# Reordering a fused decoder layer: first scores, value projections and one tile's remainder are put elsewhere in the engines' streams

## The diff under test

Four things are moved; no arithmetic is added but one exponential of a single column.

- The flag of the last tile is summed within the first value projection instead of the second, and VectorE puts the last mask on ahead of evacuating those values instead of behind.
- The first group's scores, with their maximum, subtraction and exponential, come ahead of the second half of the first query projection. The wait for the last weight units moves from the second scores to the first transposes, and ScalarE does a one-column exponential ahead of the first query evacuation.
- In the tiles with preparation of values, the value projections stand behind the scores of groups 3 and 5 and ahead of `earlier`; before, they ended groups 2 and 4. VectorE evacuates them behind the maximum and subtraction of those groups.
- The remainder of tile 5 (`rest` at u = 6) is spread: its norm and turn come later in u = 6, its router and its base matrix move into u = 7 behind the first scores, and the end of tile 5's expert output moves from group 0 to group 1.

```diff
--- before.py
+++ after.py
@@ -594,8 +594,10 @@
                     if t >= 2:
                         pool.wait_ge(sm["x3_done"], t - 1)
                     rstd_shift("v2_done", "r2_done", t)
+                    if u == LAST - 1:
+                        keys_out(LAST, 0)
                     base_residual(t)
-                if u + 1 < NT:
+                if u < LAST - 1:
                     keys_out(u + 1, 0)
 
             pool.wait_ge(sm["qx_done"], M * BT * NT)
@@ -818,7 +820,7 @@
                 pe.wait_ge(sm["cT_lo"], k + 1)
                 cols = slice((k % 2) * P, (k % 2 + 1) * P)
                 for c in range(KC):
-                    if k == 1 and c == 2:
+                    if k == 0 and c == 3:
                         flag_sum(NT - 1)
                     ins = mm3(bank[:, :], [v[:, c, cols] for v in (ctxT2 if k < 2 else pairT2)], [v[:, c, :] for v in wv2], c == 0, c == KC - 1)
                 ins.then_inc(sm["v_mm"], 1)
@@ -877,9 +879,6 @@
                     pe.wait_ge(sm["qx_done"], M)
                 if n >= 2:
                     pe.wait_ge(sm["sub_done"], n - 1)
-                if n == 1:
-                    for bank in (2, 3, 4, 5):
-                        pe.wait_ge(*evac_of(last_in(bank, NUNITS)))
                 for mp in range(2):
                     ins = mm(score_ps[g % 2][:, mp * 256:(mp + 1) * 256],
                              qx[:, c, b, 2 * mp:2 * mp + 2, :], kx[:, c, b, :, :], start=True, stop=True)
@@ -888,6 +887,9 @@
             def prob_turn(u, g):
                 n = 8 * u + g
                 pe.wait_ge(sm["exp_done"], n + 1)
+                if n == 0:
+                    for bank in (2, 3, 4, 5):
+                        pe.wait_ge(*evac_of(last_in(bank, NUNITS)))
                 if n >= 2:
                     pe.wait_ge(sm["pT_done"], n - 1)
                 for k4 in range(4):
@@ -982,8 +984,6 @@
             pe.wait_ge(sm["x1T_lo"], 2)
             project_turned(wq2, M1, (0, 1), "q_mm", firstT2)
             turn_units(BASE, REST[0])
-            pe.wait_ge(sm["y1_done"], NT)
-            project_turned(wq2, M0, (2, 3), "q_mm", firstT2)
             for u in range(NT):
                 t, w = u - 1, u - 2
                 rest, last = 0 <= t < LAST - 1, w >= 0
@@ -999,9 +999,17 @@
 
                 for g in range(8):
                     scores(u, g)
-
-                    if g == 0 and last:
+                    if u == 0 and g == 0:
+                        pe.wait_ge(sm["y1_done"], NT)
+                        project_turned(wq2, M0, (2, 3), "q_mm", firstT2)
+                    if g == (0 if u < LAST else 1) and last:
                         lora_turn(w)
+                    if u == LAST and g == 0:
+                        lora_router_in(w)
+                    if g == 3 and even:
+                        prepare(p, "v_a")
+                    if g == 5 and even:
+                        prepare(p, "v_b")
                     if g == 1 and odd:
                         prepare(p, "k_1")
                     if g == 2 and rest and odd:
@@ -1013,20 +1021,20 @@
                         if odd:
                             pe.wait_ge(sm["x1T_lo"], 2 * p + 2)
                         x2_turn(t)
-                    if g == 7 and rest:
+                    if g == 7 and rest and u < LAST - 1:
                         base_part(t, (0, 1))
                     earlier(g)
-                    if g == 5 and rest and not (even or odd):
+                    if g == 6 and rest and u == LAST - 1:
                         x2_turn(t)
+                    if g == 0 and u == LAST:
+                        base_part(w, (0, 1, 2, 3))
                     if g == 0 and even:
                         prepare(p, "ctx_a")
                         prepare(p, "ctx_b")
                     if g == 0 and odd:
                         prepare(p, "k_0")
-                    if g == 0 and last:
+                    if g == (0 if u < LAST else 1) and last:
                         lora_out(w)
-                    if g == 2 and even:
-                        prepare(p, "v_a")
                     if g == 2 and rest and not odd:
                         if even:
                             pe.wait_ge(sm["cT_lo"], 2 * p + 2)
@@ -1035,8 +1043,6 @@
                         attn_turn(t)
                     if g == 3 and rest and not odd:
                         attn_out(t)
-                    if g == 4 and even:
-                        prepare(p, "v_b")
                     if g == 1 and odd:
                         prepare(p, "x_a")
                     if g == 2 and odd:
@@ -1045,11 +1051,11 @@
                         prepare(p, "q_0")
                     if g == 5 and odd:
                         prepare(p, "q_1")
-                    if g == 6 and rest:
+                    if g == 6 and rest and u < LAST - 1:
                         if even:
                             pe.wait_ge(sm["vx_done"], 4 * (2 * p + 2))
                         lora_router_in(t)
-                    if g == 7 and rest:
+                    if g == 7 and rest and u < LAST - 1:
                         base_part(t, (2, 3))
 
             attn_turn(LAST - 1)
@@ -1233,9 +1239,11 @@
                 if c in (8, 10):
                     x1_hi((c - 8) // 2)
             act.wait_ge(sm["bias_done"], 1)
+            nc.scalar.activation(re[:, 0:1], half[:, 0:1], ACT.Exp)
             biased("q_mm", M1, bq_f, qb, "qx_done", "qb_done", 0, 0)
             first_queries((0, 1), "qx_early")
             units_hi(act, BASE)
+            exps(0, 0)
             biased("q_mm", M0, bq_f, qb, "qx_done", "qb_done", 0, 1)
             first_queries((2, 3), "qx_done")
             def hwT_evac(t):
@@ -1297,20 +1305,25 @@
                         pT_evac(u, 1)
                     if g == 3 and odd:
                         x1_hi(2 * p + 1)
-                    if g == 3 and last:
+                    if g == (3 if u < LAST else 5) and last:
                         norm3(w)
-                    if g == 4 and rest:
+                    if g == 4 and rest and u < LAST - 1:
                         norm2(t)
-                    if g == 5 and rest:
+                    if g == (5 if u < LAST - 1 else 7) and rest:
                         x2T_hi(t)
                         x2T_full(t)
-                    if g == 7 and rest:
+                    if g == 7 and rest and u < LAST - 1:
                         router_exp(t)
                     if n == 8 * NT - 1:
                         pT_evac(LAST, 6)
-                    exps(u, g)
+                    if n >= 1:
+                        exps(u, g)
+                    if u == LAST and g == 0:
+                        router_exp(w)
                     if 1 <= n and not (g == 2 and odd) and n < 8 * NT - 1:
                         pT_evac(*divmod(n - 1, 8))
+                    if u == LAST - 1 and g == 5:
+                        norm2(t)
                     if g == 1 and odd:
                         biased("k_mm", M0, bk_f, kb, "kx_done", "kb_done", p, 1)
                     if g == (2 if odd else 1):
@@ -1541,13 +1554,12 @@
                         units_lo(dve, WV)
                     search_second()
                     search_pick()
-                    if t + 1 == NT - 1:
-                        values_out(0, ps[:, 3, :])
-                    else:
+                    if t + 1 < NT - 1:
                         sum1(t)
                     apply_mask(t + 1)
                     if t + 1 == NT - 1:
                         sum1(t)
+                        values_out(0, ps[:, 3, :])
                         values_out(1, ps[:, 4, :])
                         h_lo(NT - 1)
                     norm1(t)
@@ -1678,6 +1690,8 @@
                 if c in (8, 10):
                     pair_lo((c - 8) // 2, M1, "x1T_done", "x1T_lo", firstT2)
             sum1(NT - 1)
+            row_max(0, 0)
+            less_max(0, 0)
             units_lo(dve, BASE)
             norm1(NT - 1)
             def base_sum(t):
@@ -1729,26 +1743,29 @@
                 for g in range(8):
                     n = 8 * u + g
 
-                    if g == 1 and last:
+                    if g == (1 if u < LAST else 2) and last:
                         base_sum(w)
-                    if g == 3 and even:
-                        values_out(2 * p)
                     if g == 2 and odd:
                         pair_lo(2 * p, M1, "x1T_done", "x1T_lo")
                         if rest:
                             aT_low(t)
-                    if g == 7 and rest:
+                    if g == 7 and rest and u < LAST - 1:
                         router_max(t)
-                    row_max(u, g)
-                    less_max(u, g)
-                    if g == 5 and even:
-                        values_out(2 * p + 1)
+                    if n >= 1:
+                        row_max(u, g)
+                        less_max(u, g)
+                    if g in (3, 5) and even:
```

(13 more changed lines are left out.)

## The program it belongs to

```python
s = silu(x @ w_gate.T)                       # 1376 columns
s[the 688 smallest |s| of a row] = 0
x = layernorm(x + (s * (x @ w_up.T)) @ w_down.T)

q, k, v = proj(x, Wq, bq), proj(ctx, Wk, bk), proj(ctx, Wv, bv)   # then the interference mix
scores = einsum('bhqdm,bhkdm->bhqkm', q, k) / sqrt(dk)
weights = softmax(scores, axis=3)
out = einsum('bhqkm,bhkdm->bhqdm', weights, v)
x = layernorm(x + out.reshape(b, s, dm) @ Wo.T + bo)

logits = x @ W_router.T                      # 8 experts, the best 2 kept
base = x @ W_base.T + b_base
x = layernorm(base + lora_out)
```

## The kernel as it stood

| | |
|---|---|
| time, median of 3 runs | 561.24 us |
| profiled execution's own time | 562.25 us |
| span of the profiled execution | 560.5 us |
| TensorE (PE) busy | 531.6 us, 95% |
| VectorE (DVE) busy | 385.1 us, 69% |
| ScalarE (ACT) busy | 267.2 us, 48% |
| GpSimd (POOL) busy | 111.6 us, 20% |
| TensorE's share of the chain that ended last | 85% |
| granted TensorE clock, mean | 0.995 |

### Its profile

The page is one execution under the profiler, slowest core; times in us unless marked ns, Lnnn a source line. Parts: engine busy times, 40 slices in busy tenths (PEclk is TensorE's granted clock), DMA queues, the critical chain, the costliest instruction groups (busy, mean ns, idle before and its releaser), DMA issues.

```text
span 560.5 us, 9009 instructions
## 1 busy us (share of the span) xinstructions
PE 531.6 (95%) x3188; PEld 456.8 (81%) x3188; DVE 385.1 (69%) x939; ACT 267.2 (48%) x496; POOL 111.6 (20%) x286
## 2 busy tenths in 40 slices
PE   4999889999999999989889999999999999989995
PEld 4888778888888888978778998889988899868763
DVE  2668774766768585875665767866577766878855
ACT  3576426253442626424924565345654455545631
POOL 6010103022130304001412031220312202221211
PEclk9999899999999999999999999999999999999999
DMA  8840020000000004703100001000000000000001
GB/s 247 270 164 2 5 71 2 0 1 1 1 1 1 0 1 154 222 2 129 60 1 1 1 1 39 20 2 19 2 2 19 1 1 21 1 20 2 20 0 39
DMA packets 15311, 21.66 MB, mean 39 GB/s; under 512 B 4952, under 2 KB 5464, under 8 KB 15264
## 3 DMA queue, kind: packets, MB, share of 16 engines
q1 hardware_dynamic: 15104, 21.06, 11.5%
q0 software_dynamic: 160, 0.01, 0.2%
HBM read 18.96 MB, written 2.10 MB: 38 GB/s over the span
## 4 chain that ended last, share of the span: by engine, by line
PE 85%; DVE 7%; issue 3%; ACT 2%; DMA 2%; POOL 1%; DVEq 0%; SPq 0%; POOLq 0%; ACTq 0%
PE ps L638 14%; PE ps L640 13%; PE ps L639 13%; PE ps L908 8%; PE ps L884 8%; PE ps L652 5%; PE ps L894 4%; PE ps L725 4%; PE ps L726 3%; PE ps L738 3%; PE ps L716 2%; DMA setup_d<-in_L_attn_w_gate 2%; PE ps L794 2%; PE ps L841 1%; PE ps L865 1%
## 5 line engine op out<-in xcount | busy, mean ns | idle before, releaser
L1183 ACT ACTIVATE attn_p<-attn_d 128x512 f32<-128x512 f32 x64 | 40.2, 628 | 69.6 <-DVE attn_d L1576 69.6
L638 PE MATMUL ps<-ffn_w,ffn_x 128*128 128x512 f32 (+1 forms) x192 | 73.0, 380 | 0.0
L640 PE MATMUL ps<-ffn_w,ffn_x 128*128 128x512 f32 (+1 forms) x192 | 71.1, 370 | 0.0
L639 PE MATMUL ps<-ffn_w,ffn_x 128*128 128x512 f32 (+1 forms) x192 | 71.0, 370 | 0.0
L884 PE MATMUL ps<-attn_d 128*128 128x256 f32 x256 | 66.8, 383 | 0.5 <-POOL attn_d L547 0.5
L1567 DVE TENSOR_REDUCE smax<-ps 128x8 f32<-128x512 f32 x64 | 44.0, 687 | 29.1 <-PE ps L884 28.5
L1126 ACT ACTIVATE lbT<-ffn_mag,tneg 128x1376 fp8e4<-128x1376 f32 x32 | 46.2, 1442 | 18.1 <-POOL tneg L528 17.1
L908 PE MATMUL ps<-attn_vx,attn_d 128*128 128x66 f32 x384 | 49.4, 271 | 2.6 <-DVE attn_rows L1602 2.1
L884 PEld LDWEIGHTS ps<-attn_d 128*128 128x128 f32 x256 | 45.1, 190 | 7.9 <-issue 2.4
L908 PEld LDWEIGHTS ps<-attn_vx,attn_d 128*128 128x128 f32 x384 | 46.6, 192 | 4.4 <-issue 3.2
L1576 DVE TENSOR_TENSOR attn_d<-ps,smax 128x512 f32<-128x512 f32 x64 | 44.2, 691 | 2.2
(11 more groups left out here) (245 smaller groups left out, 1189.2 us busy)
## 6 DMA issues: line engine op xcount, KB each, us to landing
setup_d<-in_L_attn_w_gate SPq DMA_DIRECT2D x2, 1024.0 KB, 8.1
out<-attn_d SPq DMA_DIRECT2D x8, 256.0 KB, 2.0
attn_m<-in_ctx SPq DMA_DIRECT2D x6, 256.0 KB, 3.2
setup_d<-in_L_attn_w_up SPq DMA_DIRECT2D x1, 1024.0 KB, 13.9
setup_a<-in_L_attn_w_up SPq DMA_DIRECT2D x1, 1024.0 KB, 16.3
setup_h<-in_L_attn_w_down SPq DMA_DIRECT2D x1, 1024.0 KB, 14.0
setup_a<-in_L_attn_w_down SPq DMA_DIRECT2D x1, 1024.0 KB, 5.1
xs<-in_x SPq DMA_DIRECT2D x1, 1024.0 KB, 6.5
```

The costliest lines, as they stand in the source:

```text
L638: mm(dst, a[1], b[0], start=first, stop=False)
L639: mm(dst, a[0], b[1], start=False, stop=False)
L640: return mm(dst, a[0], b[0], start=False, stop=last)
L1183: nc.scalar.activation(pr[g % 2], sub[g % 2], ACT.Exp).then_inc(sm["exp_done"], 1)
```

## Timing with the edit

The edit saved 0.9% of the run time.

The changed kernel takes 556.69 us (median of 15 runs, 553.70 to 559.78), the kernel before 561.95 us (15 runs beside it, 560.10 to 563.78): a ratio of 0.991, 95% interval 0.989 to 0.993, or 5.3 us less. The profiled span is 556.0 us.

What follows compares the result with a forecast made beforehand. TensorE was taken to bound the kernel, so only its idle gaps count: 1.5 + 2.8 + 1.0 + 1.5 + 0.3 = 7.1 us, less about 1 us for new waits, 6 us. Forecast 555.2 us, range 551.8 to 558.8 us.

Steps and rivals of the forecast that it cites:

- TensorE bounds the kernel: Whole kernel: TensorE is busy 95% of the span and carries 85% of the last chain; only its idle gaps can close.
- The values: Value projections: most of 3.1 us of value products' waits, plus about 1.0 us of the first tile's 2.4 us row.
- The 1.0 us: First tile: about 1.0 us of its 2.4 us row gained; the other 1.4 us lies in u = 6.
- the 2.8 us: Value products waiting 3.1 us in three places: most of it gained, since VectorE finishes its part while TensorE projects.
- The last mask: Last mask, put ahead of VectorE's 1.78 us evacuation: TensorE finds the masked product done, 1.5 us gained.
- the evacuations which were put behind the mask would hold up nobody: Behind the last mask: evacuations come later, but TensorE needs those values only some groups of matmuls on.
- The first scores: Start of the loop: the 1.58 us gap is hardly won, the second group's exponential hardly moves; 0.3 us gained.
- The sixth tile's remainder: Gaps of 1.43 and 0.83 us: 1.5 us of 2.3 us gained, as u = 6 gets shorter of filler.
- the allowance for new waits: All four moves together: about 1 us taken off the summed gains, leaving 6 us.
- the way to the other side: u = 6 runs at VectorE and ScalarE's pace, moved router steps delay u = 7's divisions: 564 us; slower, chance 0.05.
- The sum: Whole kernel: gains of 7.1 us, 6 us after about 1 us off; faster by over 0.3% has chance 0.86.

## Looking back

### Why the prediction was right in the sum and wrong in three of its four terms

The main cause of the measured 5.3 us is the move of the value projections behind the next group's scores. With it alone the kernel took 556.45 us where the kernel before took 561.59 us (ratio 0.9917, interval 0.9885 to 0.9949), and its trace runs ahead by 5.04 us, 5.0 us of it gained in the three tiles that have value projections. With only this move taken back, the changed kernel took 560.31 us, and its trace keeps 0.42 us of its gain. (A trace's gains are read from one instruction that the change doesn't reach, the reduction that completes the last mask's flag.)

- *TensorE bounds the kernel, so only its idle gaps can be won.* This held: TensorE's busy time went from 531.6 to 530.5 us and the span from 560.5 to 556.0 us.
- *The values: 2.8 us from the three waits for the division and 1.0 us from a wait for the exponential, 3.8 us.* The mechanism was right, the term too small: 5.04 us. The 1.0 us came out as said (1.0 us in the first tile by difference, about 1.15 us in all); the 2.8 us were undersized. Moving the second projection of each pair on TensorE alone brought 1.30 us in each of three tiles, 3.9 us, where the waits of before were put at 3.1 us in the profile. A listed wait is less than what it costs: in the third tile the value products showed 0.95 us idle, yet started 1.55 us behind the transposes before them, and 0.43 us behind them after, 1.12 us less; the matmuls next to the gap were also a little slower (0.91 instead of 0.84 us). The Trainium skill, page "Perfetto Trace Analysis", section "Tensor Engine Instruction (MATMUL, LD_WEIGHTS)", says that the profiler estimates the ends of matmuls instead of observing them; the difference of 0.95 and 1.12 us agrees with that. I had also taken 0.3 us off for remains, and none remained.
- *Why it works, as predicted:* before, VectorE's evacuation of the second values (1.77 us) stood between a group's subtraction and the division that the next value products wait for. With the next scores out first, VectorE does their maximum and subtraction (1.4 us) during the projection. What is left behind the projection, evacuation and division, takes 2.5 us, and TensorE has matmuls for about as long. The order on VectorE does not bring it: with only its evacuation of the first values moved, the kernel was 0.31 us later at the end of the loop, since a wait for the division of 1.19 us came in place of one for the exponential.
- *The last mask: 1.5 us.* The wait went as said: the transposes of the last masked product began 1.66 us earlier. Only 0.60 us reached the end of that stage. The step that failed is that the evacuations which were put behind the mask would hold up nobody. TensorE did get the values in time, but VectorE has the low halves of the weight units (the remainders that it subtracts out) to make behind them, and its stream had no slack there. From the mask to the first of those low halves it shows no idle time, before or after; putting the mask ahead of the first values' evacuation (1.78 us) only changes the order of the same work. All that VectorE gained is idle time ahead of the flag, 1.01 us instead of 1.57 us, so counted from the flag it reached the low halves 0.55 us earlier (11.10 instead of 11.65 us). TensorE, now 1.66 us ahead, waited 1.08 us for one of them and kept about what VectorE had gained.
- *The first scores: 0.3 us won.* They cost 0.70 us, by two runs: in the changed kernel with the value projections put back, the lead of 0.60 us turned into a lag of 0.10 us across the first tile, and in the changed kernel with the first scores put back, the lead at the second tile grew from 2.12 to 2.82 us. The prediction saw that the scores would wait for the first query evacuation (0.65 us); it missed that the turn of the second context tile, ahead of the second scores, waits for the evacuation of the query's second half, which now comes later (0.49 us). The second scores began at 274.79 instead of 273.04 us and their transposes waited another 0.87 us for the exponential: 2.01 us of gaps for one of 1.58 us. These runs' times don't tell 0.7 us apart (0.9908 with the first scores put back, 0.991 for the change); the traces do.
- *The load of the exponential's table,* 1.28 us, went off the path as meant: it stood at 273.67 us ahead of the first exponential, and at 262.28 us in the changed kernel, in a stretch in which ScalarE had stood idle for 4.83 us before. The Trainium skill, page "ScalarE: Activation LUTs", section "What ACT_TABLE_LOAD costs", puts the load at about 1283 ns, and the trace agrees. The gap didn't shrink for it: in the changed kernel the first exponential waits 0.80 us for the subtraction, and TensorE's wait is for the second exponential (0.87 us). What the load's move alone would bring, with the first scores left in place, was not run.
- *The sixth tile's remainder: 1.5 us of gaps of 1.43 and 0.83 us.* It brought 0.44 us: with it put back, the changed kernel's trace was 4.88 us early at the end and not 5.32. What failed is the allowance for new waits: the prediction put them at about 1 us for all four moves together, and here the old gaps mostly came back in other places. Without the router's and the base matrix's matmuls between, TensorE in the turn u = 6 still waits for the exponential of a group, and new gaps of 1.08 us (exponential) and 0.54 us (the router's input) replaced the old ones. TensorE's waits behind 480 us fell only from 3.8 to 3.2 us. The prediction named this as the way to the other side, and then took off too little for it.
- *The sum: 7.1 us, 6 us after 1 us for new waits, so 555.2 us in a range of 551.8 to 558.8 us.* Measured 5.3 us and 556.69 us. Terms of 3.8, 1.5, 1.5 and 0.3 us came out as 5.0, 0.6, 0.4 and -0.7 us; the total was near because the errors cancelled, which is luck: the values brought 1.2 us more than their term, the other three 3.0 us less than theirs.

Three things stay open. Of the runs' times, only the value moves stand out from their spread; the three small terms rest on single traces, though four traces with the flag's move put it at 0.60 to 0.61 us, and two comparisons give the cost of the first scores as 0.70 us. The wait of 1.08 us for the weight unit was read from the trace, not removed in a run. And the share of the first values' move is a difference of two single traces, whose runs' times are alike (ratio 0.9917 with both projections moved, 0.9916 with the second alone).

### What to carry to other kernels

When a long block on the busy engine hands its result to an engine that also serves the inner chain, issue the next step of that chain ahead of the block: the helper then works on the chain during the block and evacuates behind it. Price a gap by the starts of the instructions around it, with and without the wait (1.12 us here for a row of 0.95 us), and follow the gain to the next place where the two engines meet, for there the mask's 1.66 us shrank to 0.60: work put later on the helper engine is still ahead of everything behind it. A trace read against a fixed instruction splits a change into its moves to a few hundredths of a microsecond, where repeated times differ by some microseconds.

### What the runs showed of the hardware that was not expected

The times of one kernel spread by 1%, and the mean granted TensorE clock tells only a part of it. The kernel with only the values moved took 553.52 us in a run with a mean granted clock of 0.996 and 559.13 us in one with 0.990. But two runs of the changed kernel, both with a mean of 0.999, took 553.70 and 556.69 us, and those with 0.993 took 555.07 to 559.46 us. The run of 553.52 us is the profiled one, and a lead as large as its 2.9 us over the median of its kernel arose ahead of all that the change moves: its last flag was complete at 236.72 us, those of the other profiled runs at 238.91 to 241.14 us, and from 30 to 100 us it was granted 1.00 where each of the others was granted 0.98. What makes up the rest of the spread was not found.

Where the clock falls differs from run to run. In the run with the first scores put back it fell near 537 us: the stretch from 535 to 545 us was granted 0.83 (0.50 from 539 to 541 us, the lower level of 1.2 GHz), where the changed kernel had 1.00 in the same stretch. TensorE had been busy 9.53 of the 10 us before, and 9.32 in the changed kernel. The windows of the run with the first scores put back (window, length, busy times and counts of TensorE, its weight loads, VectorE, ScalarE, GpSimd; granted clock, DMA share, GB/s), and its four transposes in the slow stretch, which take 0.60 us in the changed kernel:

```profile
525.00:535.00 10.00, 9.53 (x49) 7.09 (x50) 4.75 (x15) 2.44 (x7) 1.06 (x3) 1.00 0.00 1
535.00:545.00 10.00, 10.00 (x44) 7.34 (x43) 5.66 (x25) 3.89 (x8) 1.06 (x3) 0.83 0.01 2
```

```profile
539.94 1.05 PE L796 MATMUL ps<-ident,attn_d 128*128 128x128 f32 x4
```

Behind the loop this run's lead shrank by 1.1 us, more than any of the three smaller moves brings or costs; what made the clock fall there in this run was not found.
